# Four-layer graph network, float32: attention products as three f32r passes, elementwise work moved to GpSimd, weights prepared layer by layer

**Profile.** How to read it: one execution, slowest core, us unless ns; L and a number is a source line. 1 busy time by engine, 2 the same in 40 slices (tenths; PEclk the granted TensorE clock), 3 DMA queues, 4 the chain that set the end, 5 groups by cost and what they waited for, 6 DMA issues and landing times.

```text
span 2005.1 us, 35716 instructions
## 1 busy us (share of the span) xinstructions
PE 1919.1 (96%) x12164; PEld 1718.7 (86%) x12164; DVE 1677.9 (84%) x4941; ACT 1252.9 (62%) x2817; POOL 561.4 (28%) x910
## 2 busy tenths in 40 slices
PE   2899999999999999999999999999999999999985
PEld 1788988888988888988888888889898889898874
DVE  5688888888888898888898888898888988888874
ACT  1566666766666766666675666676666676666652
POOL 0222233332223332223333223333223333222211
PEclk9999999999999999999999999999999999999997
DMA  5001010111010111101011101011101011100000
GB/s 183 1 1 43 26 39 22 43 43 43 33 33 22 43 43 43 41 24 34 31 43 43 43 22 43 23 43 43 43 22 43 22 43 43 43 33 12 11 12 21
DMA packets 53490, 72.28 MB, mean 36 GB/s; under 512 B 1728, under 2 KB 36544, under 8 KB 53312
## 3 DMA queue, kind: packets, MB, share of 16 engines
q1 hardware_dynamic: 53312, 70.00, 10.7%
HBM read 53.22 MB, written 16.78 MB: 35 GB/s over the span
## 4 chain that ended last, share of the span: by engine, by line
PE 93%; DVE 3%; ACT 1%; issue 1%; SPq 0%; POOL 0%; DMA 0%; POOLq 0%; DVEq 0%; ACTq 0%
PE ps L538 23%; PE ps L548 11%; PE ps L465 10%; PE ps L467 10%; PE ps L466 10%; PE ps L499 7%; PE ps L586 7%; PE ps L589 6%; PE ps L526 5%; PE ps L518 2%; PE ps L560 1%; DVE prob L440 1%; DMA bias<-L_gnn_b 0%; ACT prob L281 0%; DVE degree L432 0%
## 5 line engine op out<-in xcount | busy, mean ns | idle before, releaser
L538 PE MATMUL ps<-h,tprob 128*128 128x256 f32 x2048 | 495.3, 384 | 9.6 <-ACT tprob L294 6.0
L538 PEld LDWEIGHTS ps<-h,tprob 128*128 128x128 f32 x2048 | 373.1, 190 | 78.2 <-DVE xs L422 23.7
L274 ACT ACTIVATE ht_hi<-ps 128x512 fp32r<-128x512 f32 x320 | 192.9, 603 | 191.8 <-PE ps L499 188.5
L266 POOL TENSOR_TENSOR xs<-xs,tprob 128x256 f32<-128x256 f32 x128 | 108.3, 846 | 691.2 <-DVE tprob L459 691.2
L413 DVE CUSTOM_DVE_ANT_0 prob<-prob,pen 128x512 f32<-128x512 f32 x384 | 270.2, 722 | 25.6 <-ACT prob L281 25.2
L285 ACT ACTIVATE prob<-prob,neg_max 128x512 f32<-128x512 f32 x384 | 279.3, 734 | 2.0 <-DVE neg_max L413 2.0
L278 ACT ACTIVATE h<-ps 128x258 f32<-128x258 f32 x384 | 148.8, 388 | 194.0 <-PE ps L467 190.0
L281 ACT ACTIVATE prob<-ps,h 128x512 f32<-128x512 f32 x384 | 258.9, 701 | 4.0 <-PE ps L518 2.2
L465 PE MATMUL ps<-wg_hi,ht_hi 128*128 128x258 f32 x768 | 250.3, 326 | 6.6 <-DVE ht_lo L401 4.8
L548 PE MATMUL ps<-h,prob 128*128 128x256 f32 x1024 | 243.6, 381 | 6.0 <-DVE h L452 6.0
L294 ACT ACTIVATE tprob<-ps 128x512 f32<-128x512 f32 x256 | 154.2, 602 | 129.1 <-PE ps L526 129.0
(11 more groups left out here) (75 smaller groups left out, 3786.2 us busy)
## 6 DMA issues: line engine op xcount, KB each, us to landing
prob<-adj SPq DMA_DIRECT2D x32, 1024.0 KB, 5.2
xs<-x SPq DMA_DIRECT2D x32, 512.0 KB, 3.9
out<-xs SPq DMA_DIRECT2D x32, 512.0 KB, 2.9
prob<-L_gnn_a SPq DMA_DIRECT2D x3, 256.0 KB, 7.8
prob<-L_gnn_W SPq DMA_DIRECT2D x3, 256.0 KB, 8.2
prob<-L_gnn_w_root SPq DMA_DIRECT2D x1, 256.0 KB, 8.3
h<-L_gnn_w_rel SPq DMA_DIRECT2D x1, 256.0 KB, 8.2
h<-L_gnn_w_root SPq DMA_DIRECT2D x1, 256.0 KB, 8.4
```

The costliest lines, as they stand in the source:

```text
L274: act.activation(ht_hi[s][:, 2 * t:2 * t + 2, 0:D], ps[s][:, t, :].rearrange("p (q d) -> p q d", q=2), ACT.Copy if i == 3 else ACT.Relu).t ...
L538: mm = pe.matmul(ps[s][:, 0, 0:D], tprob[s][:, j * P:(j + 1) * P], h[s][:, j, 0:D], start=(j == 0), stop=(j == T - 1))
```

**Timings so far.**

| | before |
|---|---|
| time, median of 3 (lowest to highest) | 2006.24 us (2005.59 to 2007.92) |
| the profiled execution: its time / its span | 2006.87 us / 2005.1 us |
| PE busy | 1919.1 us (96%) |
| DVE busy | 1677.9 us (84%) |
| ACT busy | 1252.9 us (62%) |
| POOL busy | 561.4 us (28%) |
| chain of waits that ended last, share of PE | 93% |
| attention products `pd`, PE busy, layers 0 and 1 / layer 3 | 495.3 us / 243.6 us |
| DVE: three masks / clamps `cm` / clamps `oc` / scaling `sc` | 117.4 / 68.9 / 45.0 / 44.3 us |
| ACT, copy of 128x258 out of PSUM / of 128x512 (mean of one) | 388 ns / 602 ns |

**Task.**

```
layers 0, 1, 3 (attention):
  h  = relu(layernorm(x)) @ W                       # 512 x 256
  e  = leaky_relu(h@a_left [i] + h@a_right [j])     # 512 x 512
  p  = softmax(where(adj > 0, e, -big))             # over j; layer 3: over i
  o  = p @ h                                        # 512x512 @ 512x256
  x += relu(o)  (layer 0),  o  (layer 1),  elu(o)  (layer 3)
layer 2: h = relu(layernorm(x)); twice
  h  = elu(h @ w_root + b + (adj.T @ h / degree) @ w_rel[1])
  x += h
```

**Change tried.**

1. `pd` becomes `split3` (as in `vl`): rounded times rounded, rounded times rest, rest times rounded, all f32r. Its operands get a rounded part and a rest: of h by `wh` (ACT) and `wl` (POOL in layers 0 and 1, DVE in layer 3, where both also scale, so `sc` goes); of the transposed exponentials by `tp` (ACT, now rounding) and `pl` (DVE); of those of layer 3 by `hp` (ACT) and `lp` (POOL).
2. `mk`, `cm` and `oc` go from DVE to POOL.
3. Weights are loaded in the order of the layers, on four semaphores; ACT rounds them, DVE and POOL make the rests, PE waits for each layer's own.
4. All plans have new times; the distance of the batch elements in them is 58.72 (was 61.45).

```diff
@@ plans @@
-STARTS = [0.00, 61.45, 122.91, ...
+STARTS = [0.00, 58.72, 117.43, ...
@@ sync @@
-            load_adj(0, 0)
-            load_x(0, 0)
...
-            load_adj(1, 0)
-            load_x(1, 0)
-            load_x(2, 0)
-            sp.wait_ge(weights_ready, N_SPLITS)
+            load_x(0, 0)
+            load_w(w0_raw, gat_w[0], w0_in)
+            load_a(0, w0_in)
+            load_adj(0, 0)
+            load_x(1, 0)
+            load_w(w1_raw, gat_w[1], w1_in)
+            load_a(1, w1_in)
+            load_adj(1, 0)
+            load_w(w3_raw, gat_w[2], w3_in)
+            load_a(2, w3_in)
+            load_x(2, 0)
+            for i, w in enumerate((conv_root[0], conv_rel[0][1], conv_root[1], conv_rel[1][1])):
+                load_w(wc_raw[i], w, wc_in)
...
             load_adj(2, 0)
+            sp.wait_ge(w3_ready, 2)
+            load_x(3, 0)
+            sp.wait_ge(wc_ready, 4)
             load_adj(3, 0)
@@ pool @@
+                elif what == "mk" and i == 0:
+                    pool.wait_ge(adj_in[s], DMA * (n + 1))
+                    pool.tensor_scalar(pen0[s][:], adj_raw(s), 0.0, MASKED, ALU.is_le, ALU.mult)\
+                        .then_inc(masks_ready[s], 1)
...
+                elif what == "wl":
+                    pool.wait_ge(whh_ready[s], 12 * n + 4 * i + t + 1)
+                    pool.tensor_tensor(ht_lo[s][:, t, :], h[s][:, t, 0:D], ht_hi[s][:, t, 0:D].bitcast(F32),
+                                       ALU.subtract).then_inc(whl_ready[s], 1)
+                elif what == "lp":
+                    pool.wait_ge(pt_ready[s], 14 * n + 10 + t + 1)
+                    pool.tensor_tensor(pl[s][:, t, :], prob[s][:, t, :], edge[s][:, t, :].bitcast(F32),
+                                       ALU.subtract).then_inc(pl_ready[s], 1)
+                elif what == "cm":
...
+                    pool.tensor_scalar(prob[s][:, 2 + t, :], prob[s][:, 2 + t, :], 1.0, -1.0, ALU.min, ALU.add)\
+                        .then_inc(clamp_ready[s], 1)
@@ scalar @@
+                elif what == "wh" and i != 3:
+                    act.wait_ge(wh_ready[s], 12 * n + 4 * g + t + 1)
+                    act.activation(ht_hi[s][:, t, 0:D], h[s][:, t, 0:D], ACT.Copy).then_inc(whh_ready[s], 1)
...
+                elif what == "hp":
+                    act.wait_ge(p_ready[s], 12 * n + 8 + t + 1)
+                    act.activation(edge[s][:, t, :], prob[s][:, t, :], ACT.Copy).then_inc(pt_ready[s], 1)
...
-                    act.activation(tprob[s][:], ps[s][:, 1, :], ACT.Copy).then_inc(pt_ready[s], 1)
+                    act.activation(tp[s][:], ps[s][:, 1, :], ACT.Copy).then_inc(pt_ready[s], 1)
@@ vector @@
                 elif what == "nm":
-                    if i in (1, 2):
-                        dve.wait_ge(pt_ps[s], 10 * n + 4 * i)
+                    if i == 0:
+                        dve.wait_ge(masks_ready[s], 3 * n + 3)
+                    elif i in (1, 2):
+                        dve.wait_ge(att_ps[s], 12 * n + 4 * i)
...
+                elif what == "pl":
+                    dve.wait_ge(pt_ready[s], 14 * n + 4 * i + t + 1)
+                    dve.tensor_tensor(pl[s][:, t, :], ps[s][:, 1, :], tp[s][:].bitcast(F32), ALU.subtract)\
+                        .then_inc(pl_ready[s], 1)
@@ tensor @@
                 elif what == "tr":
                     if t:
-                        pe.wait_ge(pt_ready[s], 10 * n + 4 * i + t)
+                        pe.wait_ge(pl_ready[s], 12 * n + 4 * i + t)
...
-                    for j in range(T):
-                        mm = pe.matmul(ps[s][:, 0, 0:D], tprob[s][:, j * P:(j + 1) * P], h[s][:, j, 0:D],
-                                       start=(j == 0), stop=(j == T - 1))
+                    if t == 0:
+                        pe.wait_ge(whl_ready[s], 12 * n + 4 * g + 4)
+                    pe.wait_ge(pl_ready[s], 12 * n + 4 * i + t + 1)
+                    split3(ps[s][:, 0, 0:D],
+                           [(tp[s][:, j * P:(j + 1) * P], pl[s][:, t, j * P:(j + 1) * P],
+                             ht_hi[s][:, j, 0:D], ht_lo[s][:, j, :]) for j in range(T)]).then_inc(att_ps[s], 1)
```

More of the change, by code:

```diff
@@ new lines @@
+STARTS = [0.00, 58.72, 117.43, 176.15, 234.86, 293.58, 352.29, 411.01, 469.72, 528.44, 587.15, 645.87,
+          704.58, 763.30, 822.02, 880.73, 939.45, 998.16, 1056.88, 1115.59, 1174.31, 1233.02, 1291.74,
+          1350.45, 1409.17, 1467.88, 1526.60, 1585.32, 1644.03, 1702.75, 1761.46, 1820.18]
+PE_PREPARE = [(17.57, 'w1t', 0)]
+ACT_PREPARE = [(16.50, 'hi0', 0), (20.27, 'hi1', 0), (25.50, 'hi3', 0), (27.97, 'ch', 0), (27.99, 'ch', 1), (28.01, 'ch', 2), (28.03, 'ch', 3)]
+DVE_PREPARE = [(17.36, 'g0', 0), (19.63, 'g1', 0), (26.48, 'g3', 0)]
@@ L74 @@
+    135.073:cm:0:0 136.901:cm:0:1 165.180:cm:1:0 168.789:ad:2:0 170.047:ad:2:1 177.654:cm:1:1 180.730:rs:3:0
+    181.028:ad:2:2 183.250:ad:2:3 190.906:rs:3:1 222.200:lp:3:0 222.942:lp:3:1 223.002:lp:3:2 223.018:lp:3:3
+    228.013:oc:3:0 231.026:oc:3:1 231.901:ad:3:0 234.589:ad:3:1 235.341:oc:3:2 236.607:oc:3:3 238.204:ad:3:2
+    238.214:ad:3:3
 """
@@ L82, in steps_of @@
         turns += [(start + float(at), b, name, int(i), int(t)) for b, start in enumerate(STARTS)]
-    turns += [(at, -1, name, 0, 0) for at, name in prepare]
+    turns += [(at, -1, name, i, 0) for at, name, i in prepare]
     return [(b % SLOTS, b // SLOTS, name, i, t) for _, b, name, i, t in sorted(turns)]
@@ L100, in slots, with aliased @@
             return [sb(f"{name}_{s}", shape, dt) for s in range(SLOTS)]
+        def aliased(name, rounded, shape):
+            pairs = []
+            for s in range(SLOTS):
+                offset = (nc.sbuf_base + 31) // 32 * 32
+                pairs.append((sb(f"{name}_{s}", shape),
+                              nc.alloc_sbuf_tensor_at(f"{rounded}_{s}", shape, F32R, offset=offset)))
+            return [a for a, _ in pairs], [b for _, b in pairs]
         def sem(name):
@@ L159, in last @@
             return tprob[s][:, (t % 2) * D:(t % 2 + 1) * D]
-        weights_in, consts, w1_turned, wa_done, w_hi_done, weights_ready = [
-            sem(name) for name in "weights_in consts w1_turned wa_done w_hi_done weights_ready".split()]
+        consts, w0_in, w1_in, w3_in, wc_in, w1_turned, wa_done, hi_done = [
+            sem(name) for name in "consts w0_in w1_in w3_in wc_in w1_turned wa_done hi_done".split()]
+        w0_ready, w1_ready, w3_ready, wc_ready = [
+            sem(name) for name in "w0_ready w1_ready w3_ready wc_ready".split()]
         x_in, adj_in, out_stored = sems("x_in adj_in out_stored")
@@ L172, in build @@
         other_ps, = sems("other_ps")
-        pt_ps, pt_ready = sems("pt_ps pt_ready")
-        relu_ready, scaled_ready = sems("relu_ready scaled_ready")
+        whh_ready, whl_ready = sems("whh_ready whl_ready")
+        pt_ps, = sems("pt_ps")
+        pt_ready, = sems("pt_ready")
+        pl_ready, = sems("pl_ready")
+        relu_ready, = sems("relu_ready")
         x_ready, = sems("x_ready")
@@ L180, in build @@
         ce_ready, clamp_ready, elu_ready = sems("ce_ready clamp_ready elu_ready")
[L182 to L191, removed]
+        w0_raw = tprob[3][:].rearrange("p (k o) -> p k o", k=K)
+        w1_raw = h[3][:, 0:2, 0:D]
+        w1 = ps[3][:, :, 0:D]
+        w3_raw = xs[3][:, 0:2, :]
+        wc_raw = [prob[3][:, i, :].rearrange("p (k o) -> p k o", k=K) for i in range(4)]
+        vectors = [tprob[2][:], tprob[1][:], xs[3][:, 2:4, :].rearrange("p t d -> p (t d)")]
+        scratch = h[2][:, 0, 0:D]
         block = ctx.enter_context(nc.Block())
@@ L247, in _ @@
                                    pattern=[[-1, P]], channel_multiplier=1).then_inc(consts, 1)
-            for s, n, what, i, t in steps_of(POOL_PLAN):
-                if what == "rs":
+            for s, n, what, i, t in steps_of(POOL_PLAN, POOL_PREPARE):
+                if what == "lo3":
+                    pool.wait_ge(hi_done, 3)
+                    pool.tensor_tensor(wg_lo[2][:, :, 0:D], w3_raw, wg_hi[2][:, :, 0:D].bitcast(F32), ALU.subtract)\
+                        .then_inc(w3_ready, 1)
+                elif what == "cl":
+                    pool.wait_ge(hi_done, 3 + i + 1)
+                    pool.tensor_tensor(wc_lo[i // 2][:, :, (i % 2) * D:(i % 2 + 1) * D], wc_raw[i],
+                                       wc_hi[i // 2][:, :, (i % 2) * D:(i % 2 + 1) * D].bitcast(F32), ALU.subtract)\
+                        .then_inc(wc_ready, 1)
+                elif what == "mk" and i == 0:
+                    pool.wait_ge(adj_in[s], DMA * (n + 1))
+                    pool.tensor_scalar(pen0[s][:], adj_raw(s), 0.0, MASKED, ALU.is_le, ALU.mult)\
+                        .then_inc(masks_ready[s], 1)
+                elif what == "mk" and i == 1:
+                    pool.tensor_scalar(pen1[s][:], adj_raw(s), 0.0, MASKED, ALU.is_equal, ALU.mult)\
+                        .then_inc(masks_ready[s], 1)
+                elif what == "mk" and i == 2:
```

(126 more changed lines are left out.)

151 lines of the change are left out of this document (63 added, 88 removed).

**After the run.** New time over old: 1.304, so slower.

The changed kernel takes 2616.16 us (median of 4 runs, 2614.84 to 2619.82), the kernel before 2006.36 us. The ratio is 1.304, with a 95% interval of 1.302 to 1.306: 30% slower, where 6% faster was forecast. The profiled execution has a span of 2613.1 us.

The account below looks back on a forecast made before the run. The prediction took TensorE to bound the kernel. From 2006 us it took 119 for the f32r products and 15 for the start, and added 15 for stalls and a longer end: 1887 us, range 1852 to 1945 us.

Parts of the forecast that it names:

- TensorE bounds the kernel, and the three f32r passes save 0.31 us for each of 384 tiles: Attention products: TensorE, busy 497.09 of 500 us, is the limit; a tile falls from 1.73 to 1.42 us, together 119 us.
- A mask on GpSimd takes 2 to 3 us: Masks of 2048 columns moved to GpSimd: 96 of them, each estimated at 2 to 3 us.
- my own rival: Masks and clamps at 3.3 ns a column: GpSimd busy 1900 us, VectorE slowed, TensorE waiting; about 2050 us, slower 0.08.
- GpSimd comes to 1350 to 1600 us, and all engines stay under TensorE's 1800: GpSimd's busy time with 384 subtractions, 256 clamps and 96 masks: 1350 to 1600 us; no engine passes TensorE's 1800 us.
- The new stalls and a longer end cost 15 us: Chain from transpose to product one step longer, VectorE's share some 87%: 15 us added for new stalls and a longer end.
- The start saves 15 us: Launch: with x and W0 loaded first and one layer prepared, first transposes move from 35.62 to 16 to 20 us.
- VectorE stays near 1640 us: VectorE's busy time: loses 275 us of masks, clamps and scaling, gains 237 us of rests, stays near 1640 us.
- the rest of h in layer 3, put at 0.47 us: Rests added on VectorE: 128 of about 0.47 us each, beside 256 of 691 ns.

**Why the prediction was wrong.**

Predicted were 1887 us (1852 to 1945) and a 0.90 chance of faster; measured were 2616 us. The main cause of the 610 us is the move of the three masks made of `adj` from VectorE to GpSimd, which costs 382 us: with them alone put back on VectorE the changed kernel takes 2234 us. The second is the new fixed order of the steps: the kernel before, with nothing but that order, takes 2210 us in place of 2007. Both show without the f32r products: the kernel before, with nothing but the masks moved, takes 2443 us.

- *TensorE bounds the kernel, and the three f32r passes save 0.31 us for each of 384 tiles.* The size was right: the new tile takes 1.41 us against 1.73 (the 0.12 us read from one start to the next would give 1.44 for twelve; the forecast said 1.42). The step from there to the time failed. The saving counts only while TensorE is the limit, and in the changed kernel it stands still for 718 of 2613 us. With the masks back on VectorE and two of the three passes left out the kernel took 2262 us, no less than the 2234 with all three.
- *A mask on GpSimd takes 2 to 3 us.* This was an estimate without a row, and the term that was furthest off. It takes 7.1 us for the bfloat16 masks and 5.4 us for the f32r one, 19.6 us for each batch element; the whole is 628 us, not about 240. The row at hand, 846 ns for a two-input addition of 256 columns, scales to 6.8 us for 2048: I had that rate in my own rival and discounted it. The Trainium skill, in "GPSIMD Engine Reference", section "Engine selection", calls one-input work on GpSimd roughly line-rate; here it took 7.1 us for 2048 columns where VectorE took 1.22, and the clamps 2.1 us for 512, so the measurement decides against it for these operations.
- *GpSimd comes to 1350 to 1600 us, and all engines stay under TensorE's 1800.* GpSimd came to 1994 us. More important, the comparison of busy sums was the wrong question. Outside its rival the prediction had no term for what a long instruction on GpSimd makes others wait for, and that is where the time went. Two normalises of VectorE, 0.4 us each when alone, took 12.55 us beside two masks, and reciprocal roots that the normalises need stood in GpSimd's queue behind masks; TensorE, which waits for the normalises, stood still for 602 us. In the kernel before with only the masks moved, GpSimd was just 48% busy, and the time rose by 436 us all the same, by both ways. With each mask cut into eight pieces the masks no longer held VectorE (longest normalise 0.86 us, not 7.19), yet the changed kernel took 2643 us, because the wait for the roots took the place of the hold and the pieces were 117 us longer than the whole masks.
- *The new stalls and a longer end cost 15 us.* Nothing in this term stood for the new order, which was in the diff and was not compared with the old one. It costs 203 us on the old work with the masks on VectorE: once in a period TensorE runs dry while VectorE is full (busy for 5.4 of 9 us), and the next 7 us have a granted clock of 0.55.
- *The start saves 15 us, with the first transposes at 16 to 20 us.* They are at 31.9 us in the changed kernel and at 16.1 us with the masks put back. The mechanism was right, and it was undone by the masks, since the first normalise waits for all three (10.4 to 29.9 us on GpSimd).
- *VectorE stays near 1640 us.* It is at 2150. With the masks in pieces, where nothing long holds it, it is at 1749, 109 more than forecast: the rest of h in layer 3, put at 0.47 us, takes 0.84, and other steps with two SBUF inputs are longer too (the one with the row maximum 850 ns, 722 before). The 402 us from there to 2150 go with the whole masks, 371 of them in the normalises.
- *The rival, GpSimd full and VectorE slowed in the memory that both use, at 2050 us.* This is in kind what happened, though GpSimd need not be full for it. It had a chance of 0.08 where the only row at hand supported it, and it was priced at 44 of the 610 us.

Making the rests (24 subtractions for each batch element) costs 113 us with the masks back, 2234 against 2122. The clamps on GpSimd cost nothing: with them on VectorE too the kernel took 21 us more. What stays open: the 24 us between the order alone (2210) and the whole change but the masks (2234) are a sum of the rests, the roundings, the clamps, the f32r passes and the preparation, and only the rests and the clamps were taken alone. The shares don't add up as if they stood alone: the masks cost 382 us in the changed kernel and 436 in the kernel before, and with masks back and no rests made the kernel takes 2122 us, 88 less than the old work in the new order. The new order was made for masks on GpSimd, so its 203 us were measured with VectorE doing them at places meant for another engine; how it would do with fast masks on GpSimd can't be tried. Nor was the f32r product tried in the old order. And how the cost of the masks divides between held instructions and the queue is not known.

**What to carry to other kernels.**

Before work moves to GpSimd, price it per column from a row of GpSimd in the same trace, and then look at what stands behind it in the queue and which VectorE instructions run beside it: on an engine that was less than half busy, 19.6 us of masks for each batch element cost 13.6 us of time each (436 us over 32), to save VectorE 3.7. A saving on the limiting engine is worth its sum only if nothing else in the diff moves the limit, so fixed orders of steps deserve a term of their own. When an engine is idle part of the time, read its granted clock beside its busy time.

**What the runs showed that was not expected.**

- On GpSimd a second input cost less than a second operation: the 512-column clamp, one input and two operations, took 2100 ns (4.1 ns a column), a 512-column subtraction of two inputs 1440 ns (2.8). The mask of one operation, written as f32r, took 5390 ns for 2048 columns (2.6), those of two, written as bfloat16, 7130 ns (3.5). Types differ too, so the operations aren't shown to be the reason.
- A VectorE instruction that is held is counted as busy: with the masks cut into pieces VectorE's busy time fell from 2150 to 1749 us, and the time did not fall.
- Leaving out two thirds of the attention products lowered TensorE's busy time from 1920 to 1714 us and its granted clock from 0.945 to 0.891, and gained nothing.
- A VectorE step with two SBUF inputs was held for part of a mask only. In the kernel before with the masks on GpSimd, one that began 0.75 us into a mask of 7.12 us took 4.32 us and ended 2 us before the mask did; the next, still beside the same mask, took 0.68 us, as when alone.
